# A bias matmul with 3 rows of operands gets 128, all but three of them zeros

## What was changed

`ones3` and `bias3` get 128 partitions. GpSimd fills both with zeros first, and then the first three partitions are written as before: ones by a memset, the bias parts by DMA. The two lines that multiply them are unchanged and now take 128 rows. Both new waits stand in the preparation of the edges, ahead of the sweep.

```diff
-        ones3 = sb("ones3", [3, P], BF16)
+        ones3 = sb("ones3", [P, P], BF16)
         ln_eps = sb("ln_eps", [P, 1])
-        bias3 = sb("bias3", [3, 2, 2, D], BF16)
+        bias3 = sb("bias3", [P, 2, 2, D], BF16)
...
+    bias_zeroed = sem("bias_zeroed")
+    ones_ready = sem("ones_ready")
...
             act.wait_ge(bias_out, 16)
+            act.wait_ge(bias_zeroed, 1)
             for r in range(2):
-                act.dma_start(bias3[:, :, r, :], bias_parts.rearrange("t (l n) -> t l n", l=2)).then_inc(bias_in, 16)
+                act.dma_start(bias3[0:3, :, r, :], bias_parts.rearrange("t (l n) -> t l n", l=2)).then_inc(bias_in, 16)
...
-            nc.gpsimd.memset(ones3[:], 1.0).then_inc(consts, 1)
+            nc.gpsimd.memset(ones3[:], 0.0).then_inc(consts, 1)
+            nc.gpsimd.memset(bias3[:], 0.0).then_inc(bias_zeroed, 1)
             pool.wait_ge(consts, 9)
+            nc.gpsimd.memset(ones3[0:3, :], 1.0).then_inc(ones_ready, 1)
+            pool.wait_ge(ones_ready, 1)
```

## What the kernel has to compute

```python
def _sage_conv(x, src, dst, Wl, bl, Wr, num_nodes):
    agg = segment_sum(x[src], dst)
    cnt = segment_sum(ones, dst)
    mean = agg / maximum(cnt, 1.0)[:, None]
    out = mean @ Wl.T + bl + x @ Wr.T
    return out / maximum(norm(out, axis=-1, keepdims=True), 1e-12)
...
h = relu(_sage_conv(x, src, dst, W1l, b1l, W1r))
h = _sage_conv(h, src, dst, W2l, b2l, W2r)
return layernorm(x + h)
```

## The kernel as it stood

| what | number |
|---|---|
| time, median of 3 runs | 3583.46 us (3583.1 to 3586.39) |
| span of the profiled execution, first to last instruction | 3578.9 us |
| TensorE matmul busy | 3339.4 us, 93% |
| TensorE weight load busy | 2487.0 us, 69% |
| VectorE busy | 2606.9 us, 73% |
| ScalarE busy | 2246.9 us, 63% |
| GpSimd busy | 1611.5 us, 45% |
| mean granted TensorE clock, share of full speed | 0.982 |

### Its profile

The page is one execution under the profiler, slowest core; times in us unless marked ns, Lnnn a source line. Parts: engine busy times, 40 slices in busy tenths (PEclk is TensorE's granted clock), DMA queues, the critical chain, the costliest instruction groups (busy, mean ns, idle before and its releaser), DMA issues. The chain is left out here.

```text
span 3578.9 us, 69227 instructions
## 1 busy us (share of the span) xinstructions
PE 3339.4 (93%) x16022; PEld 2487.0 (69%) x16022; DVE 2606.9 (73%) x9304; ACT 2246.9 (63%) x8065; POOL 1611.5 (45%) x1763
## 2 busy tenths in 40 slices
PE   1999989999999999999999999999999799888887
PEld 0767757777777777777777777777777576666665
DVE  4888867677677677677677677777777677777775
ACT  0666656666666666666666666666666466666665
POOL 0000065565565565565565555500000166666665
PEclk9999999999999999999999999999999899999998
DMA  3333344554555554554554433433433345555553
GB/s 126 118 141 141 141 131 160 170 167 163 169 163 167 169 167 165 168 167 165 167 167 163 157 142 146 153 141 145 154 141 146 137 138 153 159 161 160 159 161 110
DMA packets 281281, 547.31 MB, mean 153 GB/s; under 512 B 60779, under 2 KB 177355, under 8 KB 280600
## 3 DMA queue, kind: packets, MB, share of 16 engines
q1 hardware_dynamic: 182832, 404.35, 31.6%
q0 software_dynamic: 64896, 111.94, 11.0%
q10 hardware_dynamic: 33512, 30.57, 2.5%
HBM read 252.48 MB, written 300.99 MB: 155 GB/s over the span
## 5 line engine op out<-in xcount | busy, mean ns | idle before, releaser
L807 PE MATMUL ps_z<-w1s_sb,xT 128*128 128x256 f32 x3128 | 785.9, 394 | 0.0
L807 PEld LDWEIGHTS ps_z<-w1s_sb,xT 128*128 128x128 f32 x3128 | 566.3, 191 | 151.3 <-issue 89.5
L747 POOL DMA_INDIRECT got<-edge_records,e_idx x232 | 227.1, 979 | 796.6 <-DVE e_idx L966 719.6
L901 ACT ACTIVATE junk<-ps_z 128x256 bf16<-128x256 f32 x782 | 293.2, 382 | 295.8 <-PE ps_z L807 236.1
L915 ACT COPY hT<-ps_hT 128x512 f32<-128x512 f32 x391 | 223.8, 572 | 333.7 <-PE ps_hT L835 333.7
L911 ACT ACTIVATE h_tile<-ps_z,rn 128x256 f32<-128x256 f32 x782 | 327.8, 472 | 148.5 <-DVE rn L402 146.9
L807 PE MATMUL ps_z2a<-w2s_sb,hT 128*128 128x256 f32 x1568 | 390.8, 392 | 0.0
L807 PE MATMUL ps_z2b<-w2s_sb,hT 128*128 128x256 f32 x1560 | 388.8, 392 | 0.0
L1039 DVE COPY xT<-ps_xT 128x512 f32<-128x512 f32 x391 | 268.6, 687 | 116.1 <-PE ps_xT L799 115.1
L807 PEld LDWEIGHTS ps_z2a<-w2s_sb,hT 128*128 128x128 f32 x1568 | 281.9, 189 | 74.7 <-issue 44.4
L807 PEld LDWEIGHTS ps_z2b<-w2s_sb,hT 128*128 128x128 f32 x1560 | 280.5, 190 | 74.3 <-issue 44.2
(11 more groups left out here) (168 smaller groups left out, 7173.1 us busy)
## 6 DMA issues: line engine op xcount, KB each, us to landing
x_tile<-x SPq DMA_DIRECT2D x195, 512.0 KB, 4.0
h_all<-h_tile SPq DMA_DIRECT2D x195, 512.0 KB, 3.6
out<-o_tile SPq DMA_DIRECT2D x195, 512.0 KB, 2.6
self_x<-own ACTq DMA_DIRECT2D x225, 128.0 KB, 3.1
h_all<-col_out SPq DMA_DIRECT2D x225, 128.0 KB
own<-h_all SPq DMA_DIRECT2D x225, 128.0 KB
x_own<-self_x SPq DMA_DIRECT2D x225, 128.0 KB, 2.4
h_all<-zeros SPq DMA_DIRECT2D x4, 1024.0 KB, 3.9
```

The lines of the kernel that those rows point to most:

```text
L747: nc.gpsimd.indirect_dma_start(got[:, q, :], None, v["recs"], bass.IndirectOffsetOnAxis(v["e_idx"][:, q:q + 1], 0)).then_inc(rec_got, 16)
L807: last = te.matmul(z[:, r, :], aT[:, r, h, :], w[:, h, :], start=False, stop=(r == 1 and h == H - 1))
L901: last = se.activation(junk1[:, r, :], ps_z1[:, r, :], ACT.Square, accum_out=ss1[:, r:r + 1])
```

## Expected

The prediction took the sweep to be bound by TensorE's matmul lane. Gains of 112 and 45 us, with under 1 us more preparation, made −157 us; less a tenth for new waits, 3440 us, range 3385 to 3530 us.

## On the chip

The edit saved 4.8% of the run time.

The changed kernel takes 3412.49 us (3409.45 to 3413.53, 4 runs) against 3583.28 us for the kernel before, measured beside it: a ratio of 0.9523 with a 95% interval of 0.951 to 0.9537. It is faster by 171 us. The span of its profiled execution is 3411.0 us (3578.9 before), the granted clock 0.982 as before.

The account below looks back on a forecast made before the run.

Parts of the forecast that it names:

- the split between the stages: Sweep: 112 us gained in 168 units beside a column block, 45 us in the other 223, nothing in the second layer.
- The price of one bias matmul: TensorE around each bias matmul: about 0.1 us lost ahead and 0.10 us behind, up to 0.2 us in all.
- its tenth for new waits: Whole kernel: a tenth taken off the −157 us sum for waits that a faster TensorE will meet.
- The cause: 3 rows among matmuls of 128: TensorE around the bias matmul: the rows make both weight loads late; 128 zero-padded rows remove up to 0.2 us each.
- zero-padded rows stream at the same cost: Bias matmul on TensorE: with 128 zero-padded rows its streaming costs the same as before.
- The rival, the change between bf16 and f32: Bias matmul: late loads come from the type change, so nothing moves, 3583 us; chance 0.14 for within 0.2%.
- up to 0.2 us per bias matmul goes: Each bias matmul on TensorE: zero-padding to 128 rows saves up to 0.2 us.
- Units without columns: 223 units: layer 2's share is lost waiting for ScalarE's h_tile, only layer 1's 0.2 us counts: 45 us.
- Units beside columns: 168 units beside a column block: all on the path, (336 + 225) x 0.2 = 112 us.
- The columns' second layer: After the sweep: no gain, since GpSimd's gathers and scatters, 1.0 us plus 0.3 to 0.5 us issue, fill most of it.
- The way to a slower end: Second layer: TensorE waits more and gets the lower clock for longer, about 3600 us; chance 0.06 for slower by over 0.2%.

## Looking back

### Why the prediction was right, and where its price was wrong

The time fell to 3412.49 us; 3440 us had been forecast, with a range of 3385 to 3530 us. The direction and the cause were right, and so was the split between the stages, but for the first 66 units. The price of one bias matmul was too low, and so were the waits that a faster TensorE meets. These two errors offset each other: with the measured price of 0.30 us the forecast's own sum would have been 561 x 0.30 + 223 x 0.30 = 235 us, or 212 us less its tenth for new waits, and 3371 us, below its range. That 3440 us came as near as it did is in part luck.

**The cause: 3 rows among matmuls of 128.** That the rows and not the types make the weight loads around the bias matmul late was the author's estimate; the kernel before alone does not show it, and the runs do. With the same buffers and only 3 rows read, the kernel took 3578.39 us (ratio to before 0.999), with 128 rows 3412.49 us. With 64 rows it took 3577.92 us and with 65 rows 3413.21 us: what counts here, among matmuls of 128 rows, is on which side of that edge the bias matmul stands. The price is 0.30 us for the way there and back. In the kernel before, a second 3-row matmul placed right behind each dense one lost next to nothing between the two (0.226 us from start to start, against 0.216 for the streaming of 512 columns) and added 62.4 us, where a loss of 0.1 us on either side of every such matmul would have added 164 by the starts. What the traces show is that across the edge the next load starts together with its own matmul instead of ahead of it, and that this matmul starts 0.10 us later than elsewhere (0.205 us behind the last transpose against 0.109, 0.315 us behind the bias matmul against 0.216). Whether TensorE is empty meanwhile they do not show. That zero-padded rows stream at the same cost held: 381 ns against 387.

**The rival, the change between bf16 and f32, is out.** In the kernel after, the bias is still bf16 between f32 matmuls, and the f32 weights are loaded as the bias matmul begins, 0.216 us ahead of the first product.

**The step that failed: "up to 0.2 us per bias matmul goes".** It was 0.30 us. Two parts were read from the starts: 0.10 us ahead of the bias matmul, 0.10 us behind it. The third lay inside the group of eight f32 products: the first of them took 0.48 us and the others 0.38, with its weight load, 0.19 us, inside its own record. The forecast divided the starts of the eight, (1.99 − 0.39) us, by 7 and took 0.23 us for the normal step; it was 0.216 us, with one of 0.320 among them.

**Units without columns: right in the last 153, not in the first 66.** The forecast had layer 1's share on the path and layer 2's lost in the wait for ScalarE's h_tile, for 45 us in all of these units. In the last 153 that is what happened. With 128 rows in layer 2's bias matmul alone such a unit went from 5.37 to 5.35 us; with layer 1 added it fell by another 0.295 us, the full price, and the 153 gained 47.9 us. The matmul lane did not wait for h_tile there before, though, only the load lane did, by 0.18 us a unit; the shortening of layer 2 is what turned into waiting. The first 66 units gained 13.6 us, 0.21 us each: near the 0.2 us of the forecast, but by another sum, since layer 2 alone gave 8.6 us there and the full change only 5.0 us more. In this stage VectorE sorts edges as well and is busy about 90% of the time; what holds these units after the change was not tried.

**Units beside columns: 112 us forecast, 102.6 measured, by two errors that offset each other.** The forecast counted all of the 0.2 us here. At 0.30 us the shares come to (342 + 225) x 0.30 = 170 us. But TensorE met new waits there: for h_tile 60.2 us where it had been 24.3, and for the column's output on ScalarE, which frees the PSUM bank, 20.0 us where there was none. These are 56 us of the missing 67. The tenth that the forecast took off its sum for such waits was too little in this stage.

**The columns' second layer: right.** It was to gain nothing, since GpSimd's chain of indirect DMAs, 1.0 us each and 0.3 to 0.5 us of issue, keeps the pace. With the 128 rows in this stage alone the kernel took 3577.78 us, against 3578.39 us with 3 rows everywhere, and TensorE's wait for the mean grew from 58.6 to 102.5 us in 500 us.

**The way to a slower end did not come about:** TensorE waited more in the second layer, but its mean granted clock there is 0.93 before and after, and 0.982 over the whole span in both.

What stays open: the run with 3 rows in the large buffers stood about 4 us under the kernel before, nearly all of it in the second layer, so that the 3.7 us which the full change gains there are hardly the rows' doing; what of the new placement or preparation does that was not tried. All 128-row neighbours of the small matmul were f32 here; among others the price was not measured.

### What to carry to other kernels

A matmul of 3 or 64 rows among matmuls of 128 cost 0.30 us more than its streaming here: look whether its weight load, and that of the next matmul, start beneath the matmul ahead, and look at the first matmul behind it singly, since a group's mean hides it. Zero rows up to the neighbours' size cost nothing here: the matmul took 381 ns against 387, and its weight load, 98 ns against 90, runs beneath the matmul ahead. Before the price is multiplied by the count, ask for each place what TensorE would wait for next: of two prices of 0.30 us each, a plain unit kept one (47.9 us in 153 units), and the columns' second layer kept nothing.

### What was not expected of the hardware

The edge lies between 64 and 65 rows: 3577.92 and 3413.21 us, with 64 rows as dear as 3. The way there and back costs 0.30 us, in three equal parts of 0.10 us, whatever streams between (256 or 512 columns). And some of what looked like a full TensorE was this loss: matmul busy time fell by 303 us, from 93% to 89% of the span, in the run with 65 rows, whose trace has every matmul of the kernel before.
